# A graph network with a residual norm: ScalarE empties all product banks, and list work moves by two visits

### What is the reference?

```python
def _edge_conv(x, src, dst, edge_attr, W, b, denom):
    msg = concatenate([x[src], edge_attr], axis=1) @ W + b
    s = segment_sum(msg, dst, num_segments=x.shape[0])
    return s / denom[:, None]

counts = segment_sum(ones(E), dst, num_segments=N)
denom = maximum(counts, 1.0)
h = _edge_conv(x, src, dst, edge_attr, W0, b0, denom)
outputs = [h]
for W, b in ((W1, b1), (W2, b2), (W3, b3)):
    cat = concatenate(outputs, axis=1)
    z = _edge_conv(cat, src, dst, edge_attr, W, b, denom)
    outputs.append(z)
x = layernorm(x + outputs[-1])
```

### What was edited?

ScalarE scales and empties all four banks; the semaphore of VectorE's bank (`p_vec`) is gone. The marks are built in a ring of three, and TensorE multiplies them one chunk behind. All list work stands two visits later (marks from visit 4, look-ups from 11, packing from 25). VectorE splits the edge features of step 1 before it computes the list rows, and computes the list places only in visit 1. Its loop has one step for two visits, with only the edge split in it.

```diff
-MARKS_AT, LOOK_AT_G, PACK_AT = 2, 9, 23
+MARKS_AT, LOOK_AT_G, PACK_AT = 4, 11, 25
...
-        MLO = carve([2, HALF, P], f16, 2)
-        MHI = carve([2, HALF, CT], f16, 2)
+        MLO = carve([3, HALF, P], f16, 2)
+        MHI = carve([3, HALF, CT], f16, 2)
...
 # store (SyncE) and scatter (GpSimd)
-                e.wait_ge(s["p_vec"], g + 2)
-                e.wait_ge(s["p_act"], g * 3 + 6)
+                e.wait_ge(s["p_act"], g * 4 + 8)
...
 # ScalarE
-                for j in (1, 2, 3):
+                for j in range(CG):
                     e.wait_ge(s["p_mm"], g * 4 + (j + 9))
                     a.activation(HS3[:, b, j, :], PBANK[j][:, :], ACT.Identity, bias=zero1[:, 0:1], scale=inv[:, g * CG + j:g * CG + j + 1]).then_inc(s["p_act"], 1)
...
-            nested(e, n_s, 0, CIT, step)
+            for i in range(SLOTS):
+                with e.If(n_s > i):
+                    step(i)
+                if i == 1:
+                    e.wait_ge(s["lows_turned"], 1)
+                    a.copy(srct[:, :], XB[0:T // 2, 0:2 * P]).then_inc(s["lows_copied"], 1)
+            nested(e, n_s, SLOTS, CIT, step)
...
 # VectorE
-            def scale_products(g):
-                b = g % 2
-                e.wait_ge(st_p[b], g // 2 * 16 + 16)
-                if g >= 2:
-                    e.wait_ge(scat[b], 64 * (g // 2))
-                e.wait_ge(s["p_mm"], g * 4 + 9)
-                v.tensor_scalar(HS3[:, b, 0, :], PBANK[0][:, :], inv[:, g * CG:g * CG + 1], None, ALU.mult).then_inc(s["p_vec"], 1)
...
             def mark(c):
-                b = c % 2
-                if c >= 2:
-                    e.wait_ge(s["mk_mm"], c - 1)
+                b = c % 3
+                if c >= 3:
+                    e.wait_ge(s["mk_mm"], c - 2)
...
+            edge_split(1)
             list_rows(((0, nlo), (2, nhi), (4, node_e)))
-            list_places()
-            edge_split(1)
-            n_c = list_chunks(e)
-
-            def group(g):
-                scale_products(g)
-                if g % 2:
-                    if g // 2 + 2 < CIT:
-                        edge_split(g // 2 + 2)
-                    else:
-                        e.sem_inc(s["ecs_full"], 1)
 
             def step(i):
-                group(2 * i)
-                group(2 * i + 1)
+                if i + 2 < CIT:
+                    edge_split(i + 2)
+                else:
+                    e.wait_ge(s["ecs_full"], i + 2)
+                    e.sem_inc(s["ecs_full"], 1)
...
+                if g == MARKS_AT:
+                    n_c.append(list_chunks(e))
                 if g == 0:
                     list_firsts(nlo[:, :], nhi[:, :], first1[:, :], 4)
                 elif g == 1:
+                    list_places()
+                elif g == 2:
                     list_ranks(3, cf[:, 6:7], 5)
...
-            for g in range(2 * SLOTS):
-                with e.If(n_s > g // 2):
-                    group(g)
-                list_work(g)
+            for i in range(SLOTS):
+                list_work(2 * i)
+                with e.If(n_s > i):
+                    step(i)
+                list_work(2 * i + 1)
                 e.sem_inc(s["tick"], 1)
...
 # TensorE
-                    e.wait_ge(s["p_act" if j else "p_vec"], g * 3 + j if j else g + 1)
+                    e.wait_ge(s["p_act"], g * 4 + j + 1)
...
+                elif g == 2:
+                    e.wait_ge(s["places_known"], 1)
+                    for w in (0, 1):
+                        last = t.transpose(XB[0:T // 2, w * P:(w + 1) * P], dst_lo[:, w * (T // 2):(w + 1) * (T // 2)], identf)
+                    last.then_inc(s["lows_turned"], 1)
+                elif g == MARKS_AT:
+                    n_c.append(list_chunks(e))
                     e.wait_ge(s["lows_copied"], 1)
-                elif MARKS_AT <= g < MARKS_AT + CUNITS[1] // 2:
+                    mark(0)
+                elif MARKS_AT < g < MARKS_AT + CUNITS[1] // 2:
+                    mark(2 * (g - MARKS_AT) - 1)
                     mark(2 * (g - MARKS_AT))
-                    mark(2 * (g - MARKS_AT) + 1)
                 elif g == MARKS_AT + CUNITS[1] // 2:
+                    mark(CUNITS[1] - 1)
```

More of the change, by code:

```diff
@@ L351, in gnn_kernel @@
             "oh_built tab_mm tab_ready os_built look_mm looked a_built a_mm a_added list_ready "
-            "p_mm p_vec p_act weights_mm weights_in sc_ready cleared "
+            "p_mm p_act weights_mm weights_in sc_ready cleared "
             "places_known lows_turned lows_copied lows_stored chunks_ready mk_built mk_mm marked tb_ready lk_built lk_mm found2 c2_hot c2_built c2_mm c2_added "
@@ L514, in _ @@
                     step(i)
-                if i == 0:
+                if i == 2:
                     e.wait_ge(s["lows_copied"], 1)
@@ L519, in _ @@
                     n_c = list_chunks(e)
-                elif i == 1:
+                elif i == 3:
                     e.wait_ge(s["lows_stored"], 32)
@@ L523, in _ @@
                         load_listed(c)
-                elif 4 <= i < 8:
-                    for c in range(max(LROWS, 2 * i - 5), min(2 * i - 3, CUNITS[1])):
+                elif 5 <= i < 9:
+                    for c in range(max(LROWS, 2 * i - 7), min(2 * i - 5, CUNITS[1])):
                         load_listed(c)
-                elif i == 10:
+                elif i == 11:
                     nested(e, n_c, 1, NU, listed_unit)
@@ L637, in scatter_step @@
                         q = i * 2 + b
-                        e.wait_ge(s["p_vec"], q + 2)
-                        e.wait_ge(s["p_act"], q * 3 + 6)
+                        e.wait_ge(s["p_act"], q * 4 + 8)
                         e.sem_inc(s["pool_tick"], 1)
@@ L734, in _ @@
             clear(0, EARLY).then_inc(s["ut_clear"], 1)
-            e.sem_inc(s["p_act"], 3)
+            e.sem_inc(s["p_act"], 4)
             e.wait_ge(s["ld_src"], 32)
@@ L802, in _ @@
             edge_cols(1)
-            e.wait_ge(s["lows_turned"], 1)
-            a.copy(srct[:, :], XB[0:T // 2, 0:2 * P]).then_inc(s["lows_copied"], 1)
             def scale_products(g):
@@ L873, in _ @@
             link = Chain(e, s["dve"])
-            for n, c in (("p_vec", 1),):
-                e.sem_inc(s[n], c)
             v.memset(EC, 0.0)
@@ L1475, in _ @@
             looked_to = lambda visit: min((2 * VISIT * visit + 2 * VISIT - 1) // HALF + 1, CUNITS[1])
+            n_c = []
             def list_work(g):
                 v_ = g - LOOK_AT_G
+                if g == MARKS_AT:
+                    n_c.append(list_chunks(e))
                 if g == 0:
@@ L1486, in list_work @@
                 elif g == MARKS_AT + CUNITS[1] // 2:
-                    nested(e, n_c, 1, NU, mark_unit)
+                    nested(e, n_c[0], 1, NU, mark_unit)
                 elif g == LOOK_AT_G - 1:
@@ L1497, in list_work @@
                 elif v_ == 12:
-                    nested(e, n_c, 1, NU, look_unit)
+                    nested(e, n_c[0], 1, NU, look_unit)
                     e.wait_ge(s["found2"], LOOKS)
@@ L1510, in list_work @@
                 elif g == PACK_AT + 5:
-                    nested(e, n_c, 1, NU, needed_unit)
+                    nested(e, n_c[0], 1, NU, needed_unit)
                     e.wait_ge(s["c2_added"], CUNITS[1])
@@ L1861, in mark @@
                 for j in range(HALF):
-                    last = t.matmul(XB[:, 0:CT], MLO[:, c % 2, j, :], MHI[:, c % 2, j, :], start=c + j == 0, stop=False)
+                    last = t.matmul(XB[:, 0:CT], MLO[:, c % 3, j, :], MHI[:, c % 3, j, :], start=c + j == 0, stop=False)
                 last.then_inc(s["mk_mm"], 1)
@@ L1897, in _ @@
             dst_before(nhi[:, :], 4)
[L1898 to L1901, removed]
             def group(g):
@@ L1951, in _ @@
             n_e, n_s2 = list_counts(e, (UNITS_R, UNITS_S))
-            e.wait_ge(s["p_vec"], n_s * 2 + 1)
-            e.wait_ge(s["p_act"], n_s * 6 + 3)
+            e.wait_ge(s["p_act"], n_s * 8 + 4)
             e.sem_inc(s["pe_tick"], 1)
```

### What does the profiler show before the change?

How to read it: one execution, slowest core, us unless ns; L and a number is a source line. 1 busy time by engine, 2 the same in 40 slices (tenths; PEclk the granted TensorE clock), 3 DMA queues, 4 the chain that set the end, 5 groups by cost and what they waited for, 6 DMA issues and landing times.

```text
span 1331.4 us, 14305 instructions
## 1 busy us (share of the span) xinstructions
PE 520.2 (39%) x2914; PEld 389.7 (29%) x2932; DVE 775.4 (58%) x2873; ACT 454.2 (34%) x1063; POOL 789.7 (59%) x729
## 2 busy tenths in 40 slices
PE   2454535767665677756645102410354500000000
PEld 1444423545453344433324101410244500000000
DVE  7786778777777555566628635754688723213200
ACT  7543422343322234334323244533445410202200
POOL 6886642665533345546467386447666457774775
PEclk9566665665667789989877555655577665555555
DMA  2565433666702335435356397749777511111111
GB/s 59 185 222 161 123 79 120 207 229 209 269 23 95 123 134 182 159 112 180 119 212 238 113 237 286 262 127 258 268 273 274 195 61 51 51 50 28 42 51 35
DMA packets 93499, 203.12 MB, mean 153 GB/s; under 512 B 19837, under 2 KB 57174, under 8 KB 93374
## 3 DMA queue, kind: packets, MB, share of 16 engines
q1 hardware_dynamic: 46686, 102.01, 22.0%
q0 software_dynamic: 27584, 44.82, 13.3%
q10 hardware_dynamic: 19104, 54.92, 11.0%
HBM read 91.51 MB, written 110.90 MB: 152 GB/s over the span
## 4 chain that ended last, share of the span: by engine, by line
DVE 37%; issue 17%; PE 14%; DMA 11%; POOL 9%; ACT 6%; another core or an unknown queue 4%; DVEq 2%; SPq 1%; POOLq 0%; ACTq 0%
DMA area<-z_of_nodes 6%; ACT area L835 5%; POOL out_rows L700 4%; DMA out_rows<-area 4%; DVE area L1102 4%; DVE AC L1535 3%; PE hp L1844 3%; DVE area L1176 3%; PE segp L1756 2%; POOL EC L693 2%; DVE area L1550 2%; POOL G L693 2%; DVE area L1302 2%; PE segp L1844 2%
## 5 line engine op out<-in xcount | busy, mean ns | idle before, releaser
L629 POOL DMA_INDIRECT G<-x_in,srci x196 | 217.3, 1109 | 143.3 <-PE segp L1756 67.3
L643 POOL DMA_INDIRECT z_of_nodes<-area,sum_rows x144 | 144.8, 1006 | 159.2 <-ACT area L813 76.5
L835 ACT ACTIVATE area<-area,AC 128x128 f32<-128x128 f32 x390 | 153.3, 480 | 15.2 <-DVE AC L1557 13.8
L673 POOL DMA_INDIRECT part_rows<-UT,AC x48 | 84.3, 1756 | 65.5 <-DVE UT L1618 51.4
L1550 DVE TENSOR_TENSOR area<-area 128x1664 f32<-128x1664 f32 x30 | 56.7, 1890 | 97.9 <-DMA area<-z_of_nodes 97.9
L660 POOL DMA_INDIRECT G<-part_rows,s0r x70 | 82.2, 1174 | 45.2 <-issue 18.6
L1963 PE MATMUL segp<-ZERO 128*128 128x390 f16 (+1 forms) x34 | 16.6, 487 | 214.7 <-DVE EC L1571 166.9
L1756 PEld LDWEIGHTS segp<-SX,G 128*128 128x128 f32 x392 | 93.1, 320 | 11.9 <-ACT SX L764 3.6
L1756 PE MATMUL segp<-SX,G 128*128 128x128 f32 x392 | 93.0, 408 | 5.1 <-ACT SX L764 3.2
L693 POOL DMA_INDIRECT EC<-z_of_nodes,idx x60 | 60.4, 1007 | 52.9 <-DVEq L1692 20.3
L775 ACT ACTIVATE UT<-segp,UT 128x1 f32 x56 | 14.6, 261 | 209.9 <-PE segp L1756 167.8
(11 more groups left out here) (462 smaller groups left out, 1591.0 us busy)
## 6 DMA issues: line engine op xcount, KB each, us to landing
z_of_nodes<-ZERO ACTq DMA_DIRECT2D x28, 1024.0 KB
part_rows<-area SPq DMA_DIRECT2D x36, 768.0 KB
area<-x_in SPq DMA_DIRECT2D x30, 832.0 KB
area<-z_of_nodes SPq DMA_DIRECT2D x30, 832.0 KB
out_rows<-area ACTq DMA_DIRECT2D x30, 832.0 KB, 3.6
part_rows<-ZERO SPq DMA_DIRECT2D x14, 768.0 KB
area<-src_low_rows SPq DMA_DIRECT2D x28, 224.0 KB
G<-x_in,srci POOLq DMA_INDIRECT x196
```

The costliest lines, as they stand in the source:

```text
L629: g.indirect_dma_start(G[:, slot, 0:D], None, x, bass.IndirectOffsetOnAxis(ap=srci[:, c:c + 1].bitcast(u32), axis=0), bounds_check=last_no ...
L643: g.indirect_dma_start(ZF, bass.IndirectOffsetOnAxis(ap=sum_rows[:, c:c + 1], axis=0), HS3[:, b, j, 3 * D:4 * D], None, bounds_check=last_ ...
L673: g.indirect_dma_start(TB3, bass.IndirectOffsetOnAxis(ap=l2_at[k - 1][:, b:b + 1], axis=0), own_row(b, w), None, bounds_check=last_part, o ...
L835: last = a.activation(XL[:, b, k], XL[:, b, k], ACT.Identity, bias=shift[:, b, r:r + 1], scale=rs[:, b, r:r + 1])
```

### What were the times without the change?

| | before |
|---|---|
| time, median of 3 | 1334.18 us (1331.97 to 1336.9) |
| profiled execution | 1333.12 us, span 1331.4 us |
| PE busy | 520.2 us, 39% |
| DVE busy | 775.4 us, 58% |
| ACT busy | 454.2 us, 34% |
| POOL busy | 789.7 us, 59% |
| DMA | 203.12 MB, mean 153 GB/s |
| eviction of one bank by ACT (L813) | 778 ns, x108 |
| scatter of one chunk by POOL (L643) | 1006 ns, x144 |

### What was expected?

No engine was taken as full: VectorE and TensorE make each other wait in the product stage. The terms sum to 29 to 35 us saved, less 2 to 5 for TensorE's products, stores and scatters: 1305 us, range 1290 to 1323.

### Faster or slower?

Faster: a run takes 1.8% less time than it did.

The changed kernel takes 1308.47 us (median of 10 runs) where the kernel before takes 1332.97 us (10 runs of the same comparison). The ratio is 0.9821, with a 95% interval of 0.9796 to 0.9846, so the change saves about 24 us.

The account below looks back on a forecast made before the run.

Parts of the forecast that it names:

- VectorE's freed time: Product stage: 36 evictions of 0.75 us, 27 us, leave VectorE; mostly hidden behind products, not counted as gain.
- The tail: Ranks to stage end: last groups run beside list work, 48.5 us becoming 25 to 30, saving 18 to 24 us.
- The marks: Visits that build marks: ring and lag save about 1 us in each of five visits, 5 us.
- Look-ups and packing: Look-up and packing visits of the product stage: 0.3 us saved in about twenty visits, 6 us.
- The head: Before the marks: two more groups pass beside list places and ranks, marks begin at about the same time, 0 us.
- The way to be slower that was named: Each group's path before store and scatter: 28 us of added ScalarE work, late list work last, 1345 us; slower 0.05.

### Why was the prediction right, and where its terms were wrong?

**What the time came from.** The changed kernel takes 1308.47 us against 1332.97 us, a ratio of 0.9821, and the profiles place all of it in the product stage, which shrank by 24.7 us. The main cause is that VectorE and TensorE wait less for each other there: TensorE's wait for built marks fell from 23.4 to 11.0 us, and its wait for an emptied bank from 16.8 to 7.3 us. The part that the changed kernel can spare least is the ring of three with the lag of one: with these two taken back the kernel took 9 us more (a ratio of 0.9889), and the stretch of the marks was 54.2 us instead of 46.6 (60.4 before).

The new place of the eviction is worth 14.2 us by itself in the kernel before, but only some 6 us beside the other parts, and that is not resolved: with the eviction back on VectorE the changed kernel still had a ratio of 0.9869 (0.9833 to 0.9905). What it keeps is the end of the stage, where the last five groups take 32.0 us with it and 40.0 us without. The later list work is worth 4.5 us by itself: in the kernel before it leaves two groups fewer behind the second ranks, so that 43.8 us become 32.2 us, and puts the same two in front of the first mark, which comes 8.4 us later. The new head costs about 9 us: with the old one the ratio was 0.9752.

The parts do not add up to the whole. All of them but the eviction bring 17 us together, while the later visits (4.5), ring and lag (9) and the head (-9), each measured by itself, would make about 4.5 us; how they share the rest is open. One part was never taken back alone: TensorE turns the list places in visit 2, and ScalarE copies them after visit 3, and no longer ahead of the first group. And up to 5 us of the whole may be faster products, as TensorE's granted clock in the stage was 0.88 where it was 0.85 before.

**VectorE's freed time is not the gain.** The prediction said that most of the 27 us that leave VectorE were hidden and did not count them. That was right: with 20.6 us of idle additions put into VectorE's stream the changed kernel had a ratio of 0.9798, no slower than without them.

**The tail.** The prediction said that the last groups, which stood behind twenty microseconds of VectorE's list work, would come freely, and took 18 to 24 us off the path for it; 16.9 us were measured (43.8 to 26.9). The direction held, the mechanism only in part. When ScalarE emptied all banks in the kernel before and nothing else was changed, the stretch took 44.2 us instead of 43.8. Between the same groups there was a gain, but a small one: the last five took 33.3 us instead of 37.9, and in the changed kernel they took 32.0 us where they took 40.0 with the eviction back on VectorE. So the mechanism is worth 5 to 8 us. Even when VectorE holds nothing, the groups come 6.7 us apart, against 7.6 us before: four scatters take 5.2 us, and the two buffers are free only after their scatters have landed. The rest of the shortening is the number of groups left in the stretch, and these groups are paid for in front. The term went wrong by reading two late evictions in the chain as the cause of the whole length.

**The marks.** The prediction had 5 us for them, and 13.8 us were measured. It counted 1 us per visit for ring and lag. In fact ring and lag brought 7.6 us in this stretch of the changed kernel. The eviction alone brought 7.0 us in that of the kernel before, but beside ring and lag it brings nothing: with the eviction back on VectorE the stretch was 44.3 us. The wait that ring and lag shorten, VectorE's for TensorE's turn before an edge split, went from about 7 to 4 us each time, and the prediction had not looked at it.

**Look-ups and packing.** Predicted were 6 us, measured 2.8 us. In the look-ups TensorE waits for VectorE's selects, 18.3 us before and 19.2 us after, and the change doesn't touch that wait.

**The head.** The prediction put the cost of two more groups ahead of the marks at zero, as they would pass beside list work. The first mark came 8.7 us later in the stage. With the marks, this is the term that failed most, and it is the one that was put at nothing. VectorE waited 2.2 us and then 8.2 us for TensorE's turns with nothing to do, while the list places stood behind these waits. With the old head the first mark was 3.2 us later than in the kernel before instead of 8.7 us.

**The sum.** 16.9 + 13.8 + 2.8 - 8.7 us is 24.8 us, and predicted were 29 to 35 us less 2 to 5 us. The forecast of 1305 us came within 4 us of the result by luck: it had 9 us too little for the marks, and this balanced what it had too much in front, in the tail and in the look-ups. The way to be slower that was named, ScalarE's added evictions in each group's path, did not come about: GpSimd waited 93.9 us for ScalarE's evictions, against 78.3 us for ScalarE's and 30.1 us for VectorE's before.

### What carries over to other kernels?

When an engine alternates between short services that others wait for and long work of its own, the number to look for is the others' wait on it, not the busy time that the service takes: 20.6 us of work without a customer cost nothing. Before a late stretch is put down to the engine that the chain names last, count what still has to come out behind it and at which pace it comes when nothing holds it; moving work so that fewer pieces are left there shortens the end, but the same pieces then stand elsewhere: here 11.6 us at the end were 4.5 us in all. And work that is moved behind a wait should be tried ahead of it too: here the list places behind the early split cost about 9 us, more than a third of what the whole change won.

### What did the runs show of the hardware that was not expected?

An eviction of 128 x 512 float32 from a product bank takes about the same on both engines, 751 ns on VectorE and 777 to 779 ns on ScalarE. In a row they cost less. Four on ScalarE took 2.79 us from the first start (663.62 us) to the last end, and a further one costs 0.67 us. On VectorE an eviction always stood alone between other work, but the next instruction began 0.67 us after its start (409.15 and 409.82 us in the kernel before), so it held the engine for no longer than one of ScalarE's.

A store of 768 KB held up the scatter that GpSimd had begun 0.3 us before the store's issue, and the next ones: from 658.5 to 660.8 us, with ScalarE alone emptying the banks of the kernel before, the DMA view counts 512 packets of the store and 6 of the scatters' queue. A scatter of 128 rows that nothing disturbed landed 2.28 us after it began; how much later a disturbed one lands was not measured.
